# Weight copies and early loads issued in lanes, and the late looks moved behind later products

## The edit

Three things. The copies to `ff_copy` go out as 512 columns (256 KB) instead of 1024 (512 KB), and in three lanes with a semaphore each: SP waits for a copy of a lane to land before it issues the next of that lane. The early loads keep their 512 KB and go in two lanes in the same way. The late looks 0 and 1 stand behind the gate stage's products 5 and 7 instead of 2 and 5, and VectorE waits for `w3` ahead of look 8 instead of look 0.

```diff
-LOOKS_AFTER = (2, 5)
+LOOKS_AFTER = (5, 7)
...
-SEGMENT = 1024
+COPY, COPY_LANES = 512, 3
+LOAD, LOAD_LANES = 1024, 2
...
+def in_lane(lane, lanes, segments):
+
+    return 16 * len(range(lane, segments, lanes))
...
                 def copy_ff(first, end):
-                    for c in range(first, end, SEGMENT):
-                        sp.dma_start(ff_copy[:, c:c + SEGMENT], io["ff"][:, c:c + SEGMENT]).then_inc(ff_copied, 16)
+                    for n in range(first // COPY, end // COPY):
+                        lane = n % COPY_LANES
+                        if n >= COPY_LANES:
+
+                            sp.wait_ge(ff_copied[lane], in_lane(lane, COPY_LANES, n))
+                        part = slice(n * COPY, (n + 1) * COPY)
+                        sp.dma_start(ff_copy[:, part], io["ff"][:, part]).then_inc(ff_copied[lane], 16)
+
+                def wait_copied(cols):
+
+                    for lane, copied in enumerate(ff_copied):
+                        sp.wait_ge(copied, in_lane(lane, COPY_LANES, cols // COPY))
+
+                def load_early():
+                    for n in range(EARLY // LOAD):
+                        lane = n % LOAD_LANES
+                        if n >= LOAD_LANES:
+
+                            sp.wait_ge(early_in[lane], in_lane(lane, LOAD_LANES, n))
+                        part = slice(n * LOAD, (n + 1) * LOAD)
+                        sp.dma_start(early[:, part], ff_copy[:, part]).then_inc(early_in[lane], 16)
...
-                sp.wait_ge(ff_copied, 16 * (EARLY // SEGMENT))
-                for c in range(0, EARLY, SEGMENT):
-                    sp.dma_start(early[:, c:c + SEGMENT], ff_copy[:, c:c + SEGMENT]).then_inc(early_in, 16)
+                wait_copied(EARLY)
+                load_early()
                 copy_ff(EARLY, FF_COLS)
...
-                        act.wait_ge(early_in, 16 * (EARLY // SEGMENT))
+                        for lane, loaded in enumerate(early_in):
+                            act.wait_ge(loaded, in_lane(lane, LOAD_LANES, EARLY // LOAD))
...
                     if n == 0:
                         dve.wait_ge(h2_in, 16 * HC)
+                    if n == HC:
                         dve.wait_ge(w3_in, 16)
```

More of the change, by code:

```diff
@@ L415, in program @@
             "x1_ready", "x1_stats", "x1_mv", "x1_rstd", "x1_normed"))
-        ff_copied, early_in, h2_in, w3_in = sem("ff_copied"), sem("early_in"), sem("h2_in"), sem("w3_in")
+        ff_copied = [sem("ff_copied%d" % n) for n in range(COPY_LANES)]
+        early_in = [sem("early_in%d" % n) for n in range(LOAD_LANES)]
+        h2_in, w3_in = sem("h2_in"), sem("w3_in")
         early_looked, late_looked, low_ready, inexact_set = sem("early_looked"), sem("late_looked"), sem("low_ready"), sem("inexact_set")
@@ L489, in _ @@
                 wait_ready(sp, ("Q", PAIRS - 1))
-                sp.wait_ge(ff_copied, 16 * (EARLY // SEGMENT))
-                for c in range(0, EARLY, SEGMENT):
-                    sp.dma_start(early[:, c:c + SEGMENT], ff_copy[:, c:c + SEGMENT]).then_inc(early_in, 16)
+                wait_copied(EARLY)
+                load_early()
                 copy_ff(EARLY, FF_COLS)
-                sp.wait_ge(ff_copied, 16 * (FF_COLS // SEGMENT))
+                wait_copied(FF_COLS)
                 wait_ready(sp, ("V", E - 1) + V_HIGH[-1])
```

## The computation

```python
x = x + xattn(layernorm(x), ctx)
x = x + ffn(layernorm(x))

def xattn(latents, context):
    lat, ctx = layernorm(latents) * ln_l_w + ln_l_b, layernorm(context) * ln_c_w + ln_c_b
    q, (k, v) = lat @ Wq, split(ctx @ Wkv)            # 256 -> 1024, 256 -> 2 x 1024
    attn = softmax(clip(q k^T / 8, -11, 11))          # per head, 112 x 375
    return (attn @ v) @ Wo + bo                        # 1024 -> 256

def ffn(x):                                            # w1, w2, h1, h2, w3 hold -1, 0, 1
    h = silu(x @ w1.T * w1_s) * (x @ w2.T * w2_s)      # 256 -> 1024
    h = gelu(h @ h1.T * h1_s)                          # 1024 -> 1024
    h = gelu(h @ h2.T * h2_s)                          # 1024 -> 1024
    return h @ w3.T * w3_s                             # 1024 -> 256
```

## Where the time went without the edit

| | us |
|---|---|
| median of 3 runs | 244.28 |
| lowest and highest of them | 243.71 and 260.23 |
| the profiled execution | 243.7 |
| span of its slowest core (core 7) | 241.9 |
| spans of all cores | 236.6 to 241.9 |
| TensorE busy on core 7 | 229.2 (95%) |
| VectorE, ScalarE, GpSimd busy | 151.5, 111.0, 61.2 |

### One profiled run, no edit

One profiled execution on the slowest core, in us unless ns is written; L12 is line 12 of the kernel. 1 busy time (PEld: TensorE's weight loads), 2 busy tenths in 40 slices (PEclk: granted clock), 3 DMA queues, 4 the chain that ended last, 5 costly groups with the idle time before them and its releaser, 6 DMA issues.

```text
span 241.9 us, 4709 instructions; the slowest of 8 cores (236.6 to 241.9 us)
## 1 busy us (share of the span) xinstructions
PE 229.2 (95%) x1892; PEld 209.5 (87%) x1892; DVE 151.5 (63%) x289; ACT 111.0 (46%) x197; POOL 61.2 (25%) x123
## 2 busy tenths in 40 slices
PE   7799999599999999999999999999799999999991
PEld 7699898479999999899898998899688998999991
DVE  2898598751962997907969059955397993232342
ACT  2467775334543543668677597209065122122100
POOL 1000693495360194910725405000000000000000
PEclk9999999869999999999999999999999999999999
DMA  5999999999459999989700000399400000000002
GB/s 106 289 306 251 215 165 163 169 161 168 131 171 276 316 262 177 160 162 163 232 3 1 3 0 4 96 284 314 176 3 0 0 0 3 0 0 0 3 4 79
DMA packets 10067, 30.33 MB, mean 125 GB/s; under 512 B 1230, under 2 KB 2757, under 8 KB 9788
## 3 DMA queue, kind: packets, MB, share of 16 engines
q1 hardware_dynamic: 9368, 29.51, 51.3%
q10 hardware_dynamic: 676, 0.49, 0.8%
HBM read 29.54 MB, written 11.99 MB: 172 GB/s over the span
## 4 chain that ended last, share of the span: by engine, by line
PE 80%; DMA 8%; DVE 4%; issue 3%; SPq 2%; ACT 0%; DVEq 0%
PE banks L572 36%; PE banks L778 20%; PE banks L655 10%; PE banks L680 7%; DMA w<-ff_copy 6%; PE banks L844 3%; PE banks L667 3%; SPq L499 2%; DMA ctx_in<-in_ctx_dram 2%; DVE full L1319 1%; PE banks L580 1%; DVE a_lo L1324 1%; PE banks L616 0%; SPq L466 0%; PE banks L590 0%
## 5 line engine op out<-in xcount | busy, mean ns | idle before, releaser
L523 POOL TENSOR_TENSOR sums<-probs 125x224 f32<-125x224 f32 x30 | 24.8, 827 | 58.9 <-DVE probs L1128 56.0
L959 ACT ACTIVATE probs<-banks 125x672 f32<-125x672 f32 x32 | 21.7, 732 | 18.2 <-PE banks L655 18.0
L1134 DVE RECIPROCAL rden<-banks 128x448 f32<-128x448 f32 (+1 forms) x8 | 22.2, 2780 | 11.7 <-PE banks L667 11.7
L1128 DVE TENSOR_SCALAR probs<-probs 125x672 f32<-125x672 f32 x32 | 23.7, 782 | 6.3 <-ACT probs L959 5.3
L1065 ACT ACTIVATE full<-banks,smalls 128x448 f32<-128x448 f32 x16 | 10.0, 637 | 36.7 <-PE banks L778 36.7
L655 PE MATMUL banks<-q_full,keys 64*125 64x112 f32 x384 | 24.0, 276 | 2.8 <-issue 2.8
L655 PEld LDWEIGHTS banks<-q_full,keys 64*125 64x125 f32 x384 | 22.3, 188 | 4.3 <-issue 3.2
L778 PE MATMUL banks<-a_hi,ff_early 128*128 128x448 f32 x64 | 23.6, 368 | 0.6 <-ACT gate L1048 0.3
L525 POOL TENSOR_TENSOR sums<-sums,probs 125x224 f32<-125x224 f32 x30 | 23.3, 778 | 2.4
L778 PE MATMUL banks<-b_hi,h 128*128 128x448 f32 x64 | 23.3, 364 | 0.0
L778 PE MATMUL banks<-b_lo,h 128*128 128x448 f32 x64 | 23.3, 364 | 0.0
(11 more groups left out here) (161 smaller groups left out, 484.0 us busy)
## 6 DMA issues: line engine op xcount, KB each, us to landing
ff_copy<-in_ff_dram SPq DMA_DIRECT2D x22, 512.0 KB, 29.0
ff_early<-ff_copy SPq DMA_DIRECT2D x12, 512.0 KB, 12.1
h<-ff_copy SPq DMA_DIRECT2D x8, 512.0 KB, 10.4
ctx_in<-in_ctx_dram SPq DMA_DIRECT2D x3, 360.0 KB
raw_kv_K<-in_wkv_K_dram SPq DMA_DIRECT2D x4, 256.0 KB, 7.0
raw_q<-in_wq_dram SPq DMA_DIRECT2D x4, 256.0 KB, 9.0
raw_o<-in_wo_dram SPq DMA_DIRECT2D x1, 1024.0 KB, 13.6
w<-ff_copy SPq DMA_DIRECT2D x1, 1024.0 KB, 15.7
```

The lines of the kernel that those rows point to most:

```text
L523: nc.gpsimd.tensor_tensor(total, p[:, :, 0, :], p[:, :, 1, :], ALU.add).then_inc(half_summed, 1)
L959: nc.scalar.activation(probs[:, g % PROBS].rearrange("p h c n -> p h (c n)"), banks[0:SP_, first:first + 2, 0:SC * NQ], ACT.Exp).then_inc( ...
L1128: nc.vector.tensor_scalar(p, p, float(np.exp(-CLIP)), float(np.exp(CLIP)), ALU.max, ALU.min).then_inc(clipped, 1)
L1134: nc.vector.reciprocal(rden[:, cols], bank(("S", t))[:, cols]).then_inc(rden_ready, 1)
```

## Forecast, written ahead of the run

TensorE, busy 95% of the span, was taken to bound the kernel. Core 7: 241.9 - 6.32 - 2.33 = 233.2; slowest core 4: 238.5 - 4.56 = 233.9, 234.3 with 0.4 left; plus 1.8: 236.1, stated 236.2 us, range 235.2 to 241.6.

## Measured

New time over old: 0.9676, so faster.

The changed kernel takes 235.74 us, the median of 10 runs (234.74 to 236.00). The kernel before takes 243.89 us (10 runs, lowest 241.97). The ratio is 0.9676, 95% interval 0.965 to 0.9702: 3.2% faster. The forecast was 236.2 us, with a range of 235.2 to 241.6.

What follows compares the result with a forecast made beforehand.

Steps and rivals of the forecast that it cites:

- The two places: Where TensorE loses time on core 7: 6.32 us in group 1's scores, 2.33 us in the gate stage.
- The first rival: Group 1: TensorE's gap stays, only the looks pay, 241.4 us; chance 0.16.
- The term of the copies: Group 1, core 7: smaller copies in three lanes give back 6.32 us, less 0.4 us of remaining gap.
- the lateness: Instruction block before group 1's gap on core 7: due at 39.1 us, out at about 43.7, so 4.6 us late.
- all of it stays: Group 1: bound on the gap, 2.77 us, if the block waits behind everything outstanding, 48 KB per engine or 4.6 us.
- The looks: Gate stage: later looks and w3 wait give core 7 back 2.33 us, core 4 nothing.
- The rival in which the gate stage keeps its loss: Gate stage: look 0 waits for h2 or two looks delay the last chunks, 237.8 us; chance 0.07.
- 50.2 on all cores: Last stages: the ruler should read 50.2 on every core, as a sign of success.
- The early loads: Before ScalarE's first look: loads in two lanes end at 97.4 us, cost nothing, with 3 to 4 us of cover.
- The mild form of that rival: ScalarE's first look: early loads land too late, at 103 to 109 us, giving 238 to 243 us; chance 0.07.
- The sum: Whole kernel: core 7 at 233.2 us, core 4 slowest at 233.9, or 234.3 with the remaining gap; plus 1.8 around it.
- So short a pause costs no clock: Group 1: a remaining TensorE gap of 0.4 us brings no fall of the clock.

Runs made afterwards that it cites:

- run 9: The kernel before with ten of 18 warm-up matmuls replaced by 45 tiny ones, shifting instruction-block boundaries, no DMA changed: 240.82 to 242.87 us, ratio 0.9941.
- run 1: The kernel before with only the late looks moved behind products 5 and 7 and the w3 wait to look 8: 241.10 us, ratio 0.9925.
- run 3: The changed kernel with copies of 512 KB instead of 256 KB, still in three lanes: 236.28 us, ratio 0.9717.
- run 4: The changed kernel with its 256 KB copies issued all at once, without waits between them: 240.68 us, ratio 0.9896.
- run 2: The changed kernel with looks and w3 wait as before and early loads all at once, leaving only the copies changed: 237.68 us, ratio 0.9783.
- run 5: The changed kernel with two lanes instead of three for the 256 KB copies: spans of 232.4 to 234.7 us.
- Runs 7 and 8: The changed kernel with looks back behind products 2 and 5 (7), or w3 wait back at look 0 (8): last stages 105.90 to 105.92, 105.91 to 106.26 us.
- Runs 6 and 11: The changed kernel with the twelve early loads issued all at once, traced twice: 235.64 us for the traced execution of the second.

## Looking back

### Why the prediction was right, and where it wasn't

**The two places.** The time came from where the prediction said: group 1 and the gate stage. That the "issue" piece is a late instruction block was argued from the earlier trace rows and is now shown by run 9, which removes it from group 1 without touching a DMA. The traces also tie the two in time. In all 22 gaps of the kernel before and of runs 1, 3 and 4 TensorE goes on 0.7 to 1.3 us after the block's packet has ended; on core 7 before, the packet ran from 43.7 to 45.6 us and TensorE went on at 46.8. The first rival, a gap that stays, is refuted by run 2.

**The term of the copies: right in size, wrong in its reason.** Of 6.32 us I gave back all but 0.4 (2.77 - 2.3 is nearer 0.5), because half the piece should halve the lateness and bring the block to 41.5 us. It came at 37.6 on core 7, the gap went altogether, and the term measured 20.85 - 14.68 = 6.17. Run 3 shows the failed step directly: with the old piece, bounded to three, six of eight cores lose nothing in group 1. Run 4 shows the other side. I had set the amount under way in lanes, 48 KB per engine or 4.6 us, equal to the old lateness and made it the bound at which "all of it stays". The profile before spoke against that comparison: a copy took 29 us from issue to landing, about nine pieces of the 3.1 us that one needs, so far more than three were queued; the count at 38 us gives eight to ten. The change cut that queue from 4.6 to 0.7 MB, and that was its effect. That the sum came out so close is luck in part: by my reason the copies of run 4, of the same half size, had to give the same term, and there core 6 lost 6.89 us.

**The lateness was mis-sized too.** I had 4.6 us, from the matmuls between two blocks in a quiet stretch (36.4) and my own correction to 39.1 for the short matmuls. With the least queued the block starts at 37.4 to 38.2 (run 5), so it was about 6 us late. The correction of 2.7 us was too large; 1.2 would have done.

**The looks.** Core 7 got back 2.79 us, not 2.33: core 4, from which the clean value was taken, had itself lost 0.46. Look 0 was forecast for about 173 - 6 = 167 us and starts at 166.89. Neither `h2` nor two looks in the last chunks delay anything. The rival in which the gate stage keeps its loss is refuted by run 1. Runs 7 and 8 add what I hadn't asked: one of the two moves would have been enough. The "50.2 on all cores" that the prediction gives for the ruler of the last stages names no mark and follows from none of its rows; the ruler that it defines reads 105.90 to 105.92.

**The early loads.** Forecast: first load at 69.2, last landed at 97.4, late copies issued by about 126, cover 3 to 4 us. Measured on core 6: 68.15, about 97.8, 124.6. ("Near 90" for the start of the late copies is 92.7 by the prediction's own rounds of 4.7 us; it measured 93.10.) The cover was thinner than forecast: ScalarE's first look stands at 99.6 to 100.5 us and the last load lands at up to 100.3, and core 3 waited 0.4 us, which cost nothing. The mild form of that rival, to which I gave 0.07, is one lane away: two lanes of copies delayed the loads by 5 us and cost core 5 4.0 us (run 5). Runs 6 and 11 show that the lanes of the loads, not those of the copies, made the cover thin.

**The sum.** The slowest core was to be core 4 with 233.9 us, or 234.3 with what was left of the gap. It was core 6 with 233.5. On all cores the piece of 144 matmuls now starts within 190.45 to 191.48 us (before 196.49 to 200.08), so which core is slowest is settled behind it. Cores 6 and 7 end their last VectorE work at 229.2 and 229.1 us and their spans at 233.5 and 231.6. The rows don't show what fills the end. With 1.8 us around the span, 233.9 would have given 235.7, the measured median; the 0.4 us too much are the gap that didn't stay.

**The clock.** "So short a pause costs no clock" was not put to the test by the change, as no pause was left, but other runs have such pauses. Behind 1.21 us of standing still (run 3, core 6) and 1.15 us (run 9, core 1) the granted clock stayed at 1.00. Behind 1.74 us (run 1, core 2) it was 0.62 over the next 4.5 us. In run 5, behind 1.93 us of standing still in 3, the granted clock was 0.84 over the next 10.4, a mean of stretches at 2.4 and at 1.2 GHz, while in the earlier trace rows 1.57 us in 4 cost nothing.

**Open.** Why the block is 6 us late when a copy needs 29 us to land, and not all of the 29, isn't settled; nor whether the piece's size has a share of its own. Both would need the order in which one DMA engine serves its queues.

### What to carry to other kernels

Where TensorE stops by "issue" among short matmuls while the DMA engines are full, look when the instruction blocks go out; if they come late there, bound how much of a bulk transfer is queued, to a few pieces, before making the pieces smaller. Then check the reader of that transfer, since too tight a bound moves the loss there, and don't bound transfers that delay nothing. A wait for a large load at the head of an in-order engine belongs ahead of the first instruction that needs those bytes, and one safe way to do it suffices.

### What the runs showed of the hardware

- The busy share of the DMA engines isn't their throughput. From all at once to three lanes it fell from 0.99 to 0.79 on core 7, and the early loads started at 65.9 and 66.5 us. Only at two lanes did the pace fall: 71.6, that is 58 us for the copies instead of 53.
- Instruction blocks have slack while the matmuls are long and none where they are short. In run 9, under the same load, the blocks of 30 to 37 and of 48.7 to 50.1 us cost nothing in group 1, where TensorE's one stop is a wait for GpSimd of 0.2 us; the one that fell due in its scores before cost 2.4 to 3.4 us of standing still. The Trainium skill (Runtime: NRT & Kernel Launch, Instruction fetch mechanics) calls the crossing mostly hidden; the traces agree except for blocks that fall due at such places under queued copies.
- The gap costs 1.2 to 2.3 times its length. Core 0 before stood still for 2.58 us and group 1 lost 3.20; core 6 in run 4 stood still for 3.40 us and lost 21.39 - 14.50 = 6.89. The rest is slower matmuls, at a granted clock of 0.50 from 47.4 to 50 us on core 6.
